# Three of the eleven shared-expert pairs before the routed tiles and eight behind them, with reshaped tile tables and reordered queues

### What does this kernel compute?

```python
h = h + _L0_ffn_ref(_layernorm(h), ...)        # 8 experts, top 2
h = h + _L1_attn_ref(_layernorm(h), ...)
...
x = _layernorm(h)                              # second mixture
idx, w = _route(x, router_w, router_b, corr_bias)
c = (one_hot(idx, E) * w[..., None]).sum(1)
h1 = silu(einsum('th,ehi->tei', x, gWg) + gbg) * (einsum('th,ehi->tei', x, gWu) + gbu)
out_e = einsum('tei,eih->teh', h1, gWd) + gbd
moe_out = einsum('te,teh->th', c, out_e)
hs = silu(x @ sWg + sbg) * (x @ sWu + sbu)     # the shared expert, every token
shared = hs @ sWd + sbd
return moe_out + shared
```

### What was edited?

Pairs 3 to 10 of the shared expert move from the routing tail to behind the last tile, where they are interleaved with the final sums; pairs 0 to 2 stay, one for each of steps 24 to 26. The table of tiles is computed on 128 partitions, one tile for each, with a scan and accumulating comparisons (11 steps in place of 15), in both layers, and layer one's table comes directly behind the third shared sum. Half of layer one's pads are issued from ScalarE's queue; all final loads go to SyncE's queue, behind the output's store of the same group. In layer zero the last pair is routed ahead of two scatters of the pair before it. The layer-0 results are loaded for summing before the weights of layer one, the large gate-and-up weight comes last, and the sums and normalisations between the layers are shifted by about one step.

```diff
...
-        SHARED = {2 * NP + 2: (0, 1), 2 * NP + 3: (2, 3), 2 * NP + 4: (4, 5), 2 * NP + 5: (6,), 2 * NP + 6: (7,),
-                  2 * NP + 7: (8,), 2 * NP + 8: (9, 10)}
+        SHARED = {2 * NP + 2: (0,), 2 * NP + 3: (1,), 2 * NP + 4: (2,)}
+        SOON = 3
...
-        TAB0 = 15
+        TAB0 = 11
...
-                row = sp.value_load(rowtab0[0:1, t:t + 1], min_val=0, max_val=XROWS0 - TS)
+                row = sp.value_load(rowtab0[t:t + 1, 0:1], min_val=0, max_val=XROWS0 - TS)
...
-            sp.wait_ge(s_hp, NT)
-            sp.dma_start(wgu_t[0:HW, :, :, :], w_gu).then_inc(s_wgu, 16)
-            sp.dma_start(wgu_t[HW:HW + 1, :, 1, :], b_gu).then_inc(s_wgu, 16)
-            for t, d in ((rt1w_t[0:HW, :, :], rt1_w), (rt1w_t[HW:HW + 1, 1, :], rt1_b), (corr_t[0:R, :], corr),
-                         (trig[0:R, :], trig_c), (tokbase[0:R, :], tokbase_c),
-                         (base1[:, :], base1_c), (thr1[0:1, :], thr1_c), (below1[0:1, :, :], below1_c),
-                         (tile1[0:1, :], tile1_c), (sgu_t[0:HW, :, :], ws_gu), (sgu_t[HW:HW + 1, 1, :], bs_gu),
-                         (sdn_t[0:HW, :, :], ws_down), (sdn_t[HW:HW + 1, 1, :], bs_down)):
-                sp.dma_start(t, d).then_inc(s_w5, 16)
             for n in range(4):
                 sp.wait_ge(s_ys0[n], 16 * ((NT - n + 3) // 4))
-            for g in range(NG):
-                if g >= 4:
-                    sp.wait_ge(s_zz, SPENT + (g - 4) // 2 + 1)
+
+            def load_y0(g):
                 n = LAST if g == NG - 1 else R
                 sp.dma_start(yl0[g % 4][0:n, :], rows_y0[g * R * K0:(g * R + n) * K0, :].rearrange("(p k) d -> p (k d)", k=K0)
                              ).then_inc(s_yl0[g % 4], 16)
+
+            for g in range(4):
+                load_y0(g)
+            sp.wait_ge(s_hp, NT)
+            for t, d in ((rt1w_t[0:HW, :, :], rt1_w), (rt1w_t[HW:HW + 1, 1, :], rt1_b), (corr_t[0:R, :], corr),
+                         (trig[0:R, :], trig_c), (tokbase[0:R, :], tokbase_c),
+                         (base1[:, :], base1_c), (sgu_t[0:HW, :, :], ws_gu), (sgu_t[HW:HW + 1, 1, :], bs_gu),
+                         (sdn_t[0:HW, :, :], ws_down), (sdn_t[HW:HW + 1, 1, :], bs_down)):
+                sp.dma_start(t, d).then_inc(s_w5, 16)
+            for g in range(4, NG):
+                sp.wait_ge(s_zz, SPENT + (g - 4) // 2 + 1)
+                load_y0(g)
+            sp.dma_start(wgu_t[0:HW, :, :, :], w_gu).then_inc(s_wgu, 16)
+            sp.dma_start(wgu_t[HW:HW + 1, :, 1, :], b_gu).then_inc(s_wgu, 16)
...
-            for e in range(E1):
+            for e in range(0, E1, 2):
                 row = sp.value_load(padtab1[0:1, e:e + 1], min_val=0, max_val=1 + E1 * CAP1)
                 sp.dma_start(rows_x1[bass.ds(row, TS), :], pad1_c[e, :, :]).then_inc(s_pad1, 16)
-            sp.wait_ge(s_tab1, SPENT + 15)
+            sp.wait_ge(s_tab1, SPENT + TAB0)
...
-            for g in range(0, NY, 2):
+            for g in range(NY):
                 load_y(g)
             for g in range(NG):
                 n = LAST if g == NG - 1 else R
                 sp.wait_ge(s_oh, SPENT + g + 1)
                 sp.dma_start(out[g, 0:n, :], oh[g % 4][0:n, :]).then_inc(s_ohs[g % 4], 16)
-                if g % 2 == 0 and g + NY < NG:
+                if g + NY < NG:
                     sp.wait_ge(s_ya, g + 1)
                     load_y(g + NY)
...
-                    dispatch0(u)
+                    gate0(u)
+                    place0_(u)
+                    dispatch0(u, 0)
+                    if r != NP - 1:
+                        dispatch0(u, 1)
                 if e < NP:
                     deviation0(e)
                     spread_embedded0(e)
                 if 0 <= r < NP:
                     choose0(r)
+                if r == NP - 1:
+                    dispatch0(u, 1)
...
             spread_summed0(0)
+            spread_rows0(0)
             spread_summed0(1)
-            spread_rows0(0)
             spread_rows0(1)
             spread_summed0(2)
...
-                if g % 2 and (g + 3) // 2 < NP:
-                    spread_rows0((g + 3) // 2)
...
-                if g % 2 and (g + 5) // 2 < NP:
-                    spread_summed0((g + 5) // 2)
+                if g % 2 == 0 and (g + 4) // 2 < NP:
+                    spread_rows0((g + 4) // 2)
+                if g % 2 == 0 and (g + 6) // 2 < NP:
+                    spread_summed0((g + 6) // 2)
...
+            act.wait_ge(s_tab1, SPENT + 1)
+            for e in range(1, E1, 2):
+                row = act.value_load(padtab1[0:1, e:e + 1], min_val=0, max_val=1 + E1 * CAP1)
+                act.dma_start(rows_x1[bass.ds(row, TS), :], pad1_c[e, :, :]).then_inc(s_pad1, 16)
             use_tables(act, ACT.Silu, 3)
...
-            def load_y(g):
-                n = LAST if g == NG - 1 else R
-                act.dma_start(yl[g % NY][0:n, :], rows_y1[g * R * K1:(g * R + n) * K1, :].rearrange("(p k) d -> p (k d)", k=K1)
-                              ).then_inc(s_yl[g % NY], 16)
-
-            for n in range(NO):
-                act.wait_ge(s_ys[n], 16 * ((NT1 - n + NO - 1) // NO))
-            for g in range(1, NY, 2):
-                load_y(g)
-            for g in range(1, NG, 2):
-                if g + NY < NG:
-                    act.wait_ge(s_ya, g + 1)
-                    load_y(g + NY)
+            for i in range(SOON, NP):
+                shared1(i)
...
             sum_rows0(0)
             norm_rows0(0)
+            stats_rows0(0)
             sum_rows0(1)
-            stats_rows0(0)
+            rows1(0)
             norm_rows0(1)
-            rows1(0)
             stats_rows0(1)
+            sum_rows0(2)
             rows1(1)
-            sum_rows0(2)
-            dve.wait_ge(s_w5, 13 * 16)
+            norm_rows0(2)
...
+                if even and (g + 4) // 2 < NP:
+                    stats_rows0((g + 4) // 2)
                 if not even and (g + 3) // 2 < NP:
-                    stats_rows0((g + 3) // 2)
+                    rows1((g + 3) // 2)
...
+                if even and (g + 6) // 2 < NP:
+                    sum_rows0((g + 6) // 2)
                 if not even and (g + 5) // 2 < NP:
-                    sum_rows0((g + 5) // 2)
-                if even and (g + 4) // 2 < NP:
-                    norm_rows0((g + 4) // 2)
-                if not even and (g + 3) // 2 < NP:
-                    rows1((g + 3) // 2)
...
             def tables1():
                 dve.wait_ge(s_cnt1, SPENT + 1)
-                dve.tensor_copy(padtab1[0:1, :], bank[5][0:1, 2 * E1:3 * E1]).then_inc(s_tab1, 1)
-                dve.tensor_tensor(cnt1[0:1, :], bank[5][0:1, 2 * E1:3 * E1], base1[0:1, :], ALU.subtract).then_inc(s_tab1, 1)
+                c1 = bank[5][:, 2 * E1:3 * E1]
+                dve.tensor_copy(padtab1[0:1, :], c1[0:1, :]).then_inc(s_tab1, 1)
+                dve.tensor_tensor(cnt1, c1, base1[:, :], ALU.subtract).then_inc(s_tab1, 1)
                 dve.wait_ge(s_tab1, SPENT + 2)
-                dve.tensor_tensor(tcmp1[0:1, :, :], cnt1[0:1, :].unsqueeze(2).broadcast_to([1, E1, THR1]),
-                                  thr1[0:1, :].unsqueeze(1).broadcast_to([1, E1, THR1]), ALU.is_gt).then_inc(s_tab1, 1)
+                dve.tensor_tensor(tcmp1, cnt1.unsqueeze(2).broadcast_to([128, E1, THR1]),
+                                  thr_t[:, :].unsqueeze(1).broadcast_to([128, E1, THR1]), ALU.is_gt).then_inc(s_tab1, 1)
                 dve.wait_ge(s_tab1, SPENT + 3)
-                dve.tensor_reduce(tiles1[0:1, :], tcmp1[0:1, :, :], AX, ALU.add).then_inc(s_tab1, 1)
+                dve.tensor_reduce(tiles1, tcmp1, AX, ALU.add).then_inc(s_tab1, 1)
                 dve.wait_ge(s_tab1, SPENT + 4)
-                dve.tensor_tensor(bcmp1[0:1, :, :], tiles1[0:1, :].unsqueeze(1).broadcast_to([1, E1 + 1, E1]),
-                                  below1[0:1, :, :], ALU.mult).then_inc(s_tab1, 1)
-                dve.tensor_scalar(delta1[0:1, :], tiles1[0:1, :], -float(TS), float(CAP1), ALU.mult, ALU.add).then_inc(s_tab1, 1)
+                dve.tensor_tensor_scan(upto1, onesr[:, 0:E1], tiles1, 0.0, ALU.mult, ALU.add).then_inc(s_tab1, 1)
+                dve.tensor_scalar(delta1, tiles1, -float(TS), float(CAP1), ALU.mult, ALU.add).then_inc(s_tab1, 1)
                 dve.wait_ge(s_tab1, SPENT + 6)
-                dve.tensor_reduce(first1[0:1, :], bcmp1[0:1, :, :], AX, ALU.add).then_inc(s_tab1, 1)
-                dve.wait_ge(s_tab1, SPENT + 7)
-                dve.tensor_tensor(ecmp1[0:1, :, :], first1[0:1, 1:E1 + 1].unsqueeze(1).broadcast_to([1, NT1, E1]),
-                                  tile1[0:1, :].unsqueeze(2).broadcast_to([1, NT1, E1]), ALU.is_le).then_inc(s_tab1, 1)
+                dve.scalar_tensor_tensor(ecmp1, upto1, tile_t[:, :], onesr[:, 0:E1], ALU.is_le, ALU.mult, accum_out=ef1
+                                         ).then_inc(s_tab1, 1)
```

(157 more changed lines are left out.)

12 lines of the change are left out of this document (3 added, 9 removed).

### Where does the old version spend its time?

The page is one execution under the profiler, slowest core; times in us unless marked ns, Lnnn a source line. Parts: engine busy times, 40 slices in busy tenths (PEclk is TensorE's granted clock), DMA queues, the critical chain, the costliest instruction groups (busy, mean ns, idle before and its releaser), DMA issues.

```text
span 1266.6 us, 22952 instructions
## 1 busy us (share of the span) xinstructions
PE 1063.6 (84%) x6733; PEld 903.4 (71%) x6733; DVE 591.5 (47%) x2018; ACT 387.8 (31%) x1303; POOL 498.5 (39%) x829
## 2 busy tenths in 40 slices
PE   5899999997399999994789999888986576899940
PEld 2898899886277777773678887777876475788830
DVE  3344545554223333332456666545543124566646
ACT  1122223222022222221255564344452010344420
POOL 0123455454411111111232345565666463366630
PEclk9987889886589999997799998888897697899975
DMA  6221312244401111115000000200020012455546
GB/s 215 68 72 59 105 59 68 70 114 124 108 24 36 40 40 40 40 37 137 23 11 12 12 21 30 89 25 26 26 63 29 22 44 80 123 140 140 140 132 200
DMA packets 49933, 90.05 MB, mean 71 GB/s; under 512 B 12245, under 2 KB 36130, under 8 KB 49399
## 3 DMA queue, kind: packets, MB, share of 16 engines
q1 hardware_dynamic: 35958, 59.82, 16.8%
q0 software_dynamic: 12480, 24.91, 6.1%
q10 hardware_dynamic: 1376, 3.86, 1.0%
HBM read 61.89 MB, written 32.01 MB: 74 GB/s over the span
## 4 chain that ended last, share of the span: by engine, by line
PE 65%; POOL 10%; issue 8%; DVE 7%; DMA 5%; ACT 3%; SPq 2%; DVEq 0%; POOLq 0%; ACTq 0%
PE ps L2099 9%; PE ps L2118 7%; PE ps L1888 6%; PE ps L2155 6%; PE ps L2358 5%; POOL rows_x L910 4%; PE ps L2373 3%; PE ps L1893 2%; DMA arena<-rows_y 2%; PE ps L2110 2%; PE ps L2163 2%; POOL arena L917 2%; ACT arena L1131 2%; PE ps L2173 2%; PE ps L2347 2%
## 5 line engine op out<-in xcount | busy, mean ns | idle before, releaser
L799 POOL DMA_INDIRECT rows_y<-arena,dst x43 | 41.3, 961 | 210.2 <-ACT arena L1091 205.9
L2099 PE MATMUL ps<-arena 96*128 (+1 forms) x344 | 123.1, 501 | 0.0
L956 POOL DMA_INDIRECT rows_y<-arena,dst x87 | 84.3, 969 | 75.7 <-issue 42.6
L910 POOL DMA_INDIRECT rows_x<-arena,pos x88 | 90.5, 1028 | 27.4 <-issue 22.7
L1131 ACT ACTIVATE arena<-arena,nmx 108x108 f32<-108x108 f32 x264 | 97.4, 373 | 9.4 <-DVE nmx L1683 9.4
L2118 PE MATMUL ps<-arena 128*128 x516 | 91.0, 326 | 1.8 <-DVE arena L1537 1.8
L2099 PEld LDWEIGHTS ps<-arena 96*128 96x128 f32 (+1 forms) x344 | 64.1, 197 | 36.6 <-issue 3.6
L1524 DVE COPY arena<-ps 128x768 f32<-128x768 f32 x43 | 41.2, 957 | 100.5 <-PE ps L2110 100.5
L2118 PEld LDWEIGHTS ps<-arena 128*128 128x128 f32 x516 | 82.8, 190 | 2.3 <-issue 2.1
L1888 PE MATMUL ps<-arena 126*108 126x193 f32 x352 | 79.4, 384 | 3.2 <-issue 1.8
L917 POOL TENSOR_TENSOR arena<-arena,rden 108x432 f32<-108x432 f32 x66 | 58.0, 906 | 50.1 <-DVE rden L1697 50.1
(11 more groups left out here) (292 smaller groups left out, 2321.1 us busy)
## 6 DMA issues: line engine op xcount, KB each, us to landing
arena<-rows_x SPq DMA_DIRECT2D x87, 112.0 KB, 2.0
arena<-in_x SPq DMA_DIRECT2D x22, 425.2 KB
arena<-in_w SPq DMA_DIRECT2D x16, 576.0 KB, 5.7
arena<-rows_x SPq DMA_DIRECT2D x43, 104.0 KB, 1.9
arena<-in_tok_w SPq DMA_DIRECT2D x1, 3780.0 KB
rows_x<-in_pad_c SPq DMA_DIRECT2D x32, 112.0 KB
arena<-rows_y SPq DMA_DIRECT2D x11, 324.0 KB
yl<-rows_y SPq DMA_DIRECT2D x21, 162.0 KB
```

Source lines behind the costliest of these rows:

```text
L910: pool.indirect_dma_start(rows_x1, bass.IndirectOffsetOnAxis(pos1[j % 4][0:n, s, k:k + 1], 0), xr[g % 8][0:n, :], None).then_inc(s_scat1[j ...
L956: pool.indirect_dma_start(rows_y1, bass.IndirectOffsetOnAxis(dst1[t % NO][:, :], 0), yt1[t % NO][:, :], None).then_inc(s_ys[t % NO], 16)
L2099: mm = pe.matmul(bank[1 + b][:, 0:F0 // 2], xt0[t % 2][0:HW + k, k, :], w1_t[0:HW + k, :, :, :].rearrange("p e k f -> p (e k f)") [:, bass ...
```

### How fast was the old version?

| stretch of the span, us | what runs | TensorE busy, us | granted clock |
|---|---|---|---|
| 300 to 350 | end of layer-0 routing, table, pads, first tiles | 24.82 | 0.50 |
| 560 to 600 | last layer-0 tiles, their scatter | 24.20 | 0.86 |
| 1000 to 1040 | tail of the layer-1 routing with shared pairs | 32.86 | 0.93 |
| 1055 to 1080 | last scatters, table, pads | 11.34 | 0.67 |
| 1085 to 1219 | the 87 tiles of layer one | 133.20 | 0.99 |
| 1219 to 1267 | final sums | 0.00 | 0.51 |

### What did the forecast say?

Where the change acts most, layer one's routing tail, the kernel was taken as bound by GpSimd's scatters and what holds them up. The terms 25 + 2.5 + 6 - 3 gave about 30 us less: 1232 us, between 1223 and 1244.

### What happened to the run time?

The edit saved 5.0% of the run time.

The changed kernel took 1204.07 us (median of 4, 1196.96 to 1206.09), against 1262.53 us for the kernel before on the same chip: ratio 0.950, 95% interval 0.946 to 0.955. The profiled execution's span is 1203.3 us, 63.3 us shorter than the 1266.6 of before.

| stretch, us in the profiled executions | before | after | difference |
|---|---|---|---|
| start to first layer-0 tile | 342.9 | 344.6 | +1.7 |
| to layer one's first transposes | 265.8 | 255.4 | -10.4 |
| to layer one's last exponential (attention stage) | 350.1 | 319.2 | -30.9 |
| to the first layer-1 tile | 121.1 | 96.3 | -24.8 |
| to the end | 186.7 | 187.8 | +1.1 |

The account below looks back on a forecast made before the run.

Parts of the forecast that it names:

- the routing tail: Layer one's routing tail: fewer shared pairs ahead of GpSimd's scatters and pads on two queues start the tiles 25 us sooner.
- the sums a step sooner: Between the layers: the reordered sums save 2 us; no gain was forecast inside layer one's attention loop.
- a risk that they would cost attention a little: Attention: shifted sums cost a little more; with TensorE's clock at half in the final sums, about 1266 us.
- The final sums: Final 48 us: eight shared pairs return where TensorE was idle, some 37 us of work beside 47 of sums; 3 us added.
- Between the layers: Between the layers: a last scatter that lands sooner and the reordered sums, together 6 us less.
- one term too large: Between the layers: with the large weights loaded later, the last scatter lands in 3 us in place of 7.13.
- Layer zero: Layer zero: two scatters, about 1.3 us apiece with their gap, move behind the last choice, 2.5 us less.

### Why was the prediction right about the routing tail and wrong about the total?

The forecast was 1232 us, 30 us faster; the kernel became 58 us faster, 1204.07 us, below the stated range.

**The step that failed: the sums a step sooner were priced only between the layers, at 2 us; their effect inside layer one's attention loop was put at nothing.** The prediction named the shifted sums once more, as a risk that they would cost attention a little; the sign of that was wrong too. The attention loop is where the main cause of the result lies. In the kernel before, TensorE waited five times in that loop, 15.3 us in all, for the normalised rows of the next pair, which VectorE made at the end of a step, behind a routing sum of GpSimd and the sums of a later pair. Around these waits the granted clock was 0.87 (between its two levels of 1.2 and 2.4 GHz), and the same matmuls took 15.5 us more busy time than in the kernel after. The new order removes both: the stage went from 350 to 319 us. With the new order alone in the kernel before, the time was 1239.10 us, 28.8 us faster (ratio 0.977, 0.973 to 0.980); with the old order put back in the changed kernel it was 1235.71 us, 30 us slower. The view of TensorE's waits over this stage would have shown it beforehand: a line of 15.3 us for just the operand that the diff moves, and a granted clock of 0.83 to 0.89 in the windows from 760 to 910 us.

That the waits also lower the clock is read from their going together; no run changed the clock alone. In the two kernels with the five waits the granted clock from 740 to 870 us was 0.88 and 0.89, in the five without them it was 1.00. The Trainium skill, "TensorE: Matmul & The Clock Gate", section "Part 1: The HAM clock gate", says that "the default state is throttled, and activity releases the throttle"; the seven traces of this loop agree.

**The routing tail: right.** 25 us were forecast, from fewer shared pairs ahead of GpSimd's scatters and pads from two queues; from the last exponential to the first tile it was 24.8 us less. GpSimd's waits for VectorE fell as forecast: the first shrank by 4.1 us, the second by 3.2 and the third by all 3.4. The same tail took 123.6 us in the kernel before with the new order and 121.1 in the kernel before, so 2 or 3 us of such a difference can be scatter. The pads had less room than forecast: they were to land before the last scatter, with the count that they wait for free near 1033 us of the old trace, 74 us after the last exponential. They started 81 us after it and ended together with the last scatter. Moving the pairs does most: with eight of them in the final sums but the pads from one queue (1213.31 us, one run) the tiles started 16.9 us sooner after the last exponential than in the kernel before, and the second queue adds the other 7.9. The second queue needs the moved pairs: with all eleven pairs in front again and the rest of the change kept, the tiles started only 1.7 us sooner, and the kernel took 1218.52 us. The Trainium skill, "Perfetto Trace Analysis", section "DMA Optimizations", says that balancing transfers over the engines that can issue them may help where generating their descriptors is the bottleneck. The 19.82 us of one queue and the 9.58 and 9.39 us of two agree.

**The final sums: right.** 3 us more were forecast and 1.1 us measured, over the tiles and the sums together. TensorE was busy for 34 of the last 47 us, in which it had been idle before, at a granted clock of 0.90 and not at half, and VectorE's work took the place of waiting: its wait for loads fell from 19.2 to 4.4 us. Against the kernel with all pairs in front the price is 3.9 us.

**Between the layers: about right, with one term too large.** 6 us were forecast: 4 from a last scatter that lands beside less loading (3 us in place of 7.13) and 2 from the reordered sums. In the two traces the scatter landed 4.8 us sooner and the way from there to the first transposes was 2.1 us shorter. But with the large weights loaded first again, the scatter still landed in 4.77 us and attention started 3.1 us later than in the changed kernel, and the time was 1203.40 us, no slower. So the late load of these weights is worth some 3 us by the trace; what gave the rest of the landing, and the 2.1 us, no run shows.

**Layer zero: right in its place, hidden in the trace.** 2.5 us were forecast from two scatters put behind the last choice. From the last exponential of layer zero to its first tile it takes 39.3 us before and 37.0 after. But the stage ahead of it ended 4 us later in the profiled run, so the first tile came 1.7 us later; the granted clock from 44 to 60 us was 0.79 there in place of 1.00. Then the first 30 us of tiles ran at 0.91 in place of 0.77, and up to its last scatter's issue the tile stage was 3.5 us shorter, which was not forecast either.

### What carries over to other kernels?

When a diff moves an operation within a loop, look in the trace for who waits for its result in every stage in which it runs, not only where the loop begins; a wait of 3 us that came back five times went with 30 us here, half of it busy time at a lower clock. Work that fills an engine's idle time ahead of a barrier can still hold up the engines on the path, since each engine works in program order; move it to where the path waits for transfers. A second queue for the transfers that end last pays only once what starts them is early enough: here it brought 7.9 us with the shared pairs moved, and 1.7 us, together with the new table, without.

### What did the runs show of the hardware?

- TensorE's clock can fall in one kernel and not in another after the same short gap. At about 36 us of the span TensorE had been idle for 1.79 us in both kernels. The 16 matmuls behind the gap took 2.85 us before, where they began at 37.50 us, and 4.52 us in the changed kernel, where they began at 35.65. From 44 to 60 us TensorE was busy for 14.55 us in both, at a granted clock of 1.00 before and 0.79 after. It was 1.00 too in the kernel before with the new order, and 0.79 to 0.89 in the four other variants of the changed kernel. Single stages can therefore differ by some microseconds between kernels; the cause is open.
- A transfer of pads whose address is loaded into a register first took its queue about 1.24 us (19.82 us for 16), and eight from each of two queues took 9.58 and 9.39 us, so here two queues did not slow each other.
- In the final sums one queue that stores and loads in turn did as well as two: with no shared work beside it the stretch from the first tile to the end was 183.9 us, against 186.7 and 187.9 in two kernels with loads from two queues.
